# TensorE's layer loop cut ahead of the scores, and the first values product behind the weighted values

## The diff under test

In TensorE's slot three calls move from its end to its beginning, each with the tile number one higher. The loop's body therefore begins with the scores. In the stream of instructions the scores and the attention products stand where they stood, between the gate product and the query product; the first half of the values product of a tile, which stood ahead of the gate product, now stands behind the attention products.

```diff
             def slot(tile):
+                scores(tile(2))
+                attend(tile(3))
+                values(tile(1), 0)
                 queries(tile(0), 1)
                 keys(tile(0), 0)
                 down(tile(7))
...
                 hidden_up(tile(6))
                 attention_turned(tile(3))
                 probabilities_turned(tile(2))
-                values(tile(0), 0)
                 hidden_gate(tile(5))
-                scores(tile(1))
-                attend(tile(2))
 
             run_flat(pe, slot)
```

## The program it belongs to

```python
def attn_layer(x, Wqkv, qs, ksc, Wo):
    q, k, v = jnp.split(x @ Wqkv, 3, -1)          # 16 heads of 64
    ...
    q = l2norm(q) * qs;  k = l2norm(k) * ksc      # then rotary, with scales
    ...
    out = local_attention(q, k, v)                # windows of 32, looks one window back
    return out @ Wo

def ffn_layer(x, g, bln, W1, b1, W2, b2):
    ...                                           # layer norm
    a, gate = jnp.split(xn @ W1 + b1, 2, -1)
    return a * jax.nn.gelu(gate, approximate=False) @ W2 + b2
```

## Baseline

| | |
|---|---|
| time, median of 3 (lowest to highest) | 4279.43 us (4277.0 to 4284.05) |
| the profiled execution: its time / its span | 4280.44 us / 4278.5 us |
| busy: PE, PEld, DVE, ACT, POOL | 92%, 77%, 81%, 78%, 64% |
| 3000 to 3500 us, of 500 us: PE, DVE, ACT, POOL busy | 490.52, 453.36, 454.48, 380.49 us |

### Its profile

The page is one execution under the profiler, slowest core; times in us unless marked ns, Lnnn a source line. Parts: engine busy times, 40 slices in busy tenths (PEclk is TensorE's granted clock), DMA queues, the critical chain, the costliest instruction groups (busy, mean ns, idle before and its releaser), DMA issues. The chain is left out here.

```text
span 4278.5 us, 192301 instructions
## 1 busy us (share of the span) xinstructions
PE 3922.0 (92%) x73440; PEld 3294.1 (77%) x73441; DVE 3477.7 (81%) x6455; ACT 3345.8 (78%) x6195; POOL 2759.5 (64%) x3194
## 2 busy tenths in 40 slices
PE   6999779866778999999999999999999999999997
PEld 4555437644458888888888888888888888888886
DVE  6888475464568999999989999999999999999994
ACT  4777445543348998999989999899989999899995
POOL 3333146641466777777777777777777777777772
PEclk9999899987879999999999999999999999999999
DMA  4000046447111112211122111311122111221111
GB/s 169 1 0 0 16 137 216 157 139 292 53 46 48 48 47 65 63 47 48 47 77 57 44 46 46 84 50 48 47 68 60 46 48 47 78 57 47 47 44 39
DMA packets 155926, 290.43 MB, mean 68 GB/s; under 512 B 35600, under 2 KB 58256, under 8 KB 152080
## 3 DMA queue, kind: packets, MB, share of 16 engines
q1 hardware_dynamic: 147632, 271.29, 21.5%
q0 software_dynamic: 8192, 17.84, 1.4%
HBM read 87.68 MB, written 62.91 MB: 35 GB/s over the span
## 5 line engine op out<-in xcount | busy, mean ns | idle before, releaser
L2833 POOL TENSOR_TENSOR d_rc<-d_rc,d_rs 128x512 f32<-128x512 f32 x768 | 967.9, 1282 | 277.6 <-DVE d_rs L2900 230.5
L2403 PE MATMUL d_pair<-d_W_parts,d_xs_high 128*128 128x512 f32 x2304 | 782.9, 421 | 71.8 <-issue 37.8
L2843 POOL TENSOR_TENSOR d_rc<-d_rc,d_inv 128x1024 f32<-128x1024 f32 x384 | 723.8, 1906 | 112.0 <-DVE d_inv L2921 111.9
L2650 ACT ACTIVATE d_sq<-d_pair 128x512 f32<-128x512 f32 x768 | 455.5, 593 | 181.4 <-DVE d_rs L2900 118.4
L2900 DVE TENSOR_TENSOR d_rc<-d_pair,d_rot 128x512 f32<-128x512 f32 x768 | 524.2, 683 | 18.0 <-ACT d_sq L2650 11.9
L2900 DVE TENSOR_TENSOR d_rs<-d_pair,d_rot 128x512 f32<-128x512 f32 x768 | 522.1, 680 | 0.0
L2403 PEld LDWEIGHTS d_pair<-d_W_parts,d_xs_high 128*128 128x128 f32 x2304 | 389.9, 191 | 163.5 <-issue 101.9
L2403 PE MATMUL d_pair<-d_W_parts,d_xs_low 128*128 128x512 f32 x1152 | 458.7, 398 | 0.0
L2910 DVE TENSOR_REDUCE d_ss<-d_sq 128x16 f32<-128x1024 f32 x384 | 448.2, 1208 | 0.0
L2928 DVE TENSOR_REDUCE d_mx<-d_pair 128x16 f32<-128x1024 f32 x192 | 235.1, 1225 | 220.5 <-PE d_pair L2489 220.5
L2550 PEld LDWEIGHTS d_pair<-d_OT,d_Wo 128*128 128x128 f32 x3072 | 376.2, 193 | 18.4 <-issue 1.5
(11 more groups left out here) (395 smaller groups left out, 9829.5 us busy)
## 6 DMA issues: line engine op xcount, KB each, us to landing
d_VW<-d_V SPq DMA_DIRECT2D x768, 128.0 KB, 2.4
d_VW<-d_V SPq DMA_DIRECT2D x576, 64.0 KB, 2.0
projection_parts<-b_table SPq DMA_DIRECT2D x36, 512.0 KB, 5.5
d_W_parts<-projection_parts SPq DMA_DIRECT2D x36, 512.0 KB, 5.8
leaf_rows<-a_zeros SPq DMA_DIRECT2D x12, 1152.0 KB, 14.6
q_xrow<-leaf_rows SPq DMA_DIRECT2D x24, 576.0 KB
leaf_out<-q_yrow SPq DMA_DIRECT2D x24, 512.0 KB
b_table<-Wqkv_dram SPq DMA_DIRECT2D x36, 256.0 KB, 5.3
```

Source lines behind the costliest of these rows:

```text
L2403: mm = nc.tensor.matmul(target, x_part[:, t.par, :], W_parts[:, c, w_part, :].bitcast(F32R), start=n == 0, stop=n == 2)
L2650: nc.scalar.activation(sq[:, half, 512 * j:512 * j + 512], ps[:, j, :], ACT.Square).then_inc(s[f"s{qk}{j}_ready"], 1)
L2833: nc.gpsimd.tensor_tensor(own[:, :, a, :], own[:, :, a, :], other[:, :, 1 - a, :], ALU.add).then_inc(s[f"add{qk}_ready"], 1)
L2843: nc.gpsimd.tensor_tensor(heads(rc[:, t.par, half, :]), heads(rc[:, t.par, half, :]), inv[:, t.par, half, :].unsqueeze(2).to_broadcast([12 ...
```

## Expected

The prediction took TensorE to bound the layer loop, with VectorE (DVE) behind it. From 4279 us it took 28 us for the jump and 12 us for the values product beside the query product: 4239 us, between 4218 and 4265.

## Timing with the edit

Faster: a run takes 1.1% less time than it did.

The changed kernel took 4232.55 us (median of 3, 4231.37 to 4232.97) against 4279.43 us before: 46.9 us less, a ratio of 0.9891 with a 95% interval of 0.9877 to 0.9905. The profiled execution's span is 4229.5 us.

What follows compares the result with a forecast made beforehand.

Steps and rivals of the forecast that it cites:

- TensorE's stream is the bound: Layer loop, last two thirds of the span: PE busy 9 tenths or more, so time leaves only by leaving TensorE's stream.
- The jump: Loop's jump, moved from behind the attention products to behind the gate product: 0.3 of 0.38 us hidden, 92 times, 28 us.
- a gap that merely moves: Weaker outcome: the jump's gap only moves and only part of the values product's term comes, about 4267 us.
- The values product beside the query product: Behind the attention products: values product runs straight into query product, 0.70 us instead of 0.79; up to 17 us, 12 taken.
- The scores' earliness: Scores end some 0.78 us sooner, which shortens VectorE's wait; not counted in the sum.
- The strongest way to be slower: Jump's gap stays, delays scores; late values product holds ScalarE: 0.15 us a tile, 29 us more, 4308 us; slower 0.06.

## Afterwards

### Why the prediction was right, and where its reasons were not

The prediction was 4239 us, in a range from 4218 to 4265, and the measured time is 4232.55 us, 46.9 us less than before. The main cause: between the attention products, 256 short instructions (128 weight loads, 128 matmuls) that leave TensorE nothing queued, and the product behind them, the sequencer (the part of TensorE that issues its instructions and does its waits) did the loop's jump and computed the values to wait for. The change took the jump out of that place and left a product there that needs two bookkeeping instructions and not three. The stretch from the attention products to the next product fell by 0.56 us in a pair of tiles (3.376 to 2.814), and with it the pair, from 30.93 to 30.37 us, 92 times.

**That TensorE's stream is the bound, and that only what leaves it counts: right.** It was the reason for the forecast. I had read 9 tenths busy in all slices of the layers, but the first two and the last show 7 or 8; the 490.5 us of 500 are firmer ground. Two waits more behind the attention products made the changed kernel slower (ratio to the kernel before 0.9928, without them 0.9891); the same two ahead of the projection, behind long products, cost nothing (0.9884).

**The jump, 0.3 us of 0.38 us hidden, 28 us: right, and near in size.** Behind the attention products the jump's slot fell by 0.38 us against the other. Ahead of the scores it still leaves 0.09 us (the scores take 1.490 us in that slot, 1.401 in the other), so 0.29 us is hidden, 27 us. Two kernels with the changed kernel's products in the changed order show it by themselves: with the loop cut ahead of the projection, behind long products, 4230.19 us; cut between the scores and the attention products, 4269.06 us. The latter is also what I had named as the weaker outcome, a gap that merely moves (4267 us); in the changed kernel it didn't come.

**The values product beside the query product, 12 us: about the size, but by luck, for the cause was wrong.** I read that a product with another in front of it takes 0.70 us and one behind other work 0.79, and took it for the price of the neighbourhood. But where the values product stood before, between the turned probabilities and the gate product, it lengthened the stream by 0.70 us as well (2.33 us with it, 1.63 without). The 0.09 us belongs to what stands behind the attention products: the query product's waits take three instructions of the sequencer, the values product's two. 0.09 us in each slot is 17 us in 92 pairs. But with the values product moved and the jump left in place, the jump's slot took 1.88 us as before. So the split between the jump and the bookkeeping, 0.38 and 0.18 us of a pair or 0.47 and 0.09, depends on which is taken out first; their sum, 0.56 us, doesn't.

**The scores' earliness, left out of the sum: the step that was missing.** I had written that the scores end 0.78 us sooner, which shortens VectorE's wait, and had put that at nothing, since TensorE is the bound. VectorE's wait did fall, from 1.1 to 0.42 us a tile. But TensorE also waited for VectorE: the down product waits until VectorE has centred the scores (subtracted their row maxima), and in one slot of each pair it was TensorE that stood still, 0.13 us, under the name "issue" in the profile, as if no engine had been waited for. That is 12 us.

Where the scores did not come sooner, such waits, and the rest of the jump in its new place, took most of what the jump gave. With the loop cut ahead of the scores but the values product left in its place, a pair gained 0.35 us behind the attention products and gave back 0.10 in the scores, where the jump now stood, 0.03 at the down product, which waited in both slots, and 0.16 at the second values product, which waited for VectorE to read the query product. A pair was 0.08 us shorter, and the kernel took 4274.22 us, 11 us less than before and not the 28 to 35 of the jump. With the values product moved but the loop cut where it was, a pair was 0.19 us shorter. Together it is 0.56 us, twice the sum of 0.08 and 0.19: the cut takes away time in which VectorE used to catch up, and the move brings VectorE forward so that it is ready. That rests on the traces, one execution each. The times do not show it clear of their noise: the cut alone has a ratio of 0.9975, the move alone 0.9928, together some 42 us, against 47 for the whole change, each known to about 6.

Summed over the 92 pairs: jump -35 and +10 in the scores, bookkeeping -17, waits for VectorE -12, so -54, of which the medians of whole pairs show -52. The changes of layer gave some 6 us more, and the first eight slots, which are written out, took 9 us longer. Why they did wasn't tried. So the sum of 40 us came as near to the 46.9 as it did partly because what it left out, 12 and 6 us on one side and 9 on the other, half cancelled.

**The strongest way to be slower**, a late values product that holds ScalarE, didn't come: ScalarE takes it 0.2 us after its last matmul ends in one slot and 0.4 us in the other, and hardly ever waits for it (2 times in 130).

### What to carry to other kernels

An engine that is busy for 98% of a stretch can still lose time to its sequencer: look for where a run of short instructions ends, since there the jump and every computed wait from the third instruction on were paid, and move them behind long ones. Idle time put down to "issue" may be a wait for another engine; compare it with the end of what that engine did. Before a gap is closed, ask whose lateness it hid: here the same cut made a pair 0.08 us shorter by itself, and 0.37 us shorter (30.73 to 30.37) once the scores came sooner.

### What the runs showed of the hardware that was not expected

A loop body of four slots on TensorE, some 2,870 instructions in the trace, made the kernel 637 us slower (4916.77 us against 4279.43). It was fetched anew on each of 46 turns, 0.19 MB each; the body of two slots, some 1,440, was not. TensorE's idle time in the loop rose by 443 us; the rest is 197 us more of busy time for the same matmuls, at a granted clock of 0.93 in the layers and not 1.00. The Trainium skill, "Runtime: NRT & Kernel Launch", section "Instruction fetch mechanics", says that TensorE's instruction memory holds 2048 instructions, filled in blocks of 256, and that a taken branch whose target isn't in the current window of two pages has to fetch the target first. The runs agree with the 2048, with the step between 1,440 and 2,870. They do not agree with the window of two pages for TensorE: a body of 1,440 instructions is longer than two blocks, and its 92 jumps brought no instruction traffic (56 packets in all) and lasted 0.21 us each.

The jump took more than its instruction: `COMPARE_BRANCH` lasts 207 ns in TensorE's records (45 ns in ScalarE's, 50 to 56 in most of VectorE's and GpSimd's), and with the register instructions around it 0.38 to 0.47 us were open. The instructions that carry computed waits follow each other by 0.08 to 0.13 us in TensorE's sequencer, and at the end of the attention products two of them are free.
